# Cross-attention with a routed feed-forward layer: the rounded relu output written by ScalarE instead of VectorE

**Profiler page.** One profiled execution on the slowest core, in us unless ns is written; L12 is line 12 of the kernel. 1 busy time (PEld: TensorE's weight loads), 2 busy tenths in 40 slices (PEclk: granted clock), 3 DMA queues, 4 the chain that ended last, 5 costly groups with the idle time before them and its releaser, 6 DMA issues.

```text
span 679.5 us, 12226 instructions
## 1 busy us (share of the span) xinstructions
PE 620.1 (91%) x4204; PEld 548.9 (81%) x4204; DVE 553.7 (81%) x1162; ACT 244.0 (36%) x341; POOL 282.6 (42%) x224
## 2 busy tenths in 40 slices
PE   5976889979999989989999999989999999999993
PEld 3775679869879879869979879778888888898793
DVE  4888997997999999997999995976768668768770
ACT  2352332352243252252243242245245235334430
POOL 3364244235136225225136132123675647557471
PEclk9997789998989989997999999999999999999997
DMA  7698100000000000000000000155542551552410
GB/s 248 245 234 196 63 14 20 31 0 31 31 0 31 31 0 31 31 0 31 31 0 31 31 1 32 40 187 218 193 170 101 197 199 56 204 186 98 165 43 13
DMA packets 25782, 58.85 MB, mean 87 GB/s; under 512 B 4704, under 2 KB 16992, under 8 KB 22944
## 3 DMA queue, kind: packets, MB, share of 16 engines
q1 hardware_dynamic: 19568, 44.77, 19.7%
q0 software_dynamic: 4896, 12.87, 5.5%
q10 hardware_dynamic: 1296, 0.93, 0.5%
HBM read 40.27 MB, written 17.60 MB: 85 GB/s over the span
## 4 chain that ended last, share of the span: by engine, by line
PE 58%; DVE 22%; issue 15%; ACT 1%; DMA 1%; DVEq 0%; POOLq 0%; SPq 0%
PE ps L1103 27%; PE ps L1081 10%; DVE hh L733 7%; PE ps L1019 5%; PE ps L1041 4%; DVE SC L654 4%; PE ps L969 3%; DVE Zn L704 3%; DVE hl L735 2%; PE ps L989 2%; PE ps L1002 2%; PE ps L1059 1%; PE ps L950 1%; PE ps L1028 1%; PE ps L1117 1%
## 5 line engine op out<-in xcount | busy, mean ns | idle before, releaser
L488 ACT ACTIVATE hf<-ps,b_cur 128x512 f32<-128x512 f32 (+1 forms) x136 | 91.7, 675 | 180.4 <-PE ps L1081 123.1
L340 POOL TENSOR_TENSOR SC<-SC,mx 128x1024 f32<-128x1024 f32 x32 | 63.2, 1975 | 203.1 <-DVE mx L657 203.1
L735 DVE TENSOR_TENSOR hl<-hf,hh 128x512 fp32r<-128x512 f32 (+1 forms) x136 | 129.0, 949 | 4.7
L1103 PE MATMUL ps<-odd_w2h,hh 128*128 128x256 f32 x384 | 110.3, 287 | 6.1 <-DVE hl L735 6.1
L1103 PE MATMUL ps<-odd_w2h,hl 128*128 128x256 f32 x384 | 107.9, 281 | 0.0
L1103 PE MATMUL ps<-odd_w2l,hh 128*128 128x256 f32 x384 | 107.8, 281 | 0.0
L733 DVE CAST hh<-hf 128x512 fp32r<-128x512 f32 (+1 forms) x136 | 73.5, 541 | 29.9 <-ACT hf L488 29.8
L1103 PEld LDWEIGHTS ps<-odd_w2h,hh 128*128 128x128 f32 x384 | 72.5, 189 | 8.5 <-issue 4.5
L1019 PEld LDWEIGHTS ps<-vcur,PT 128*128 128x128 f32 x512 | 65.3, 204 | 15.6 <-issue 12.0
L1019 PE MATMUL ps<-vcur,PT 128*128 128x34 f32 x512 | 66.5, 288 | 8.7 <-DVE slot_i L722 8.6
L1103 PEld LDWEIGHTS ps<-odd_w2l,hh 128*128 128x128 f32 x384 | 72.5, 189 | 0.3
(11 more groups left out here) (179 smaller groups left out, 1332.1 us busy)
## 6 DMA issues: line engine op xcount, KB each, us to landing
stage<-in_L_ffn_w_dram SPq DMA_DIRECT2D x18, 1024.0 KB, 5.8
sorted_rows<-fill SPq DMA_DIRECT2D x1, 4626.0 KB, 26.1
shared_region<-sorted_rows SPq DMA_DIRECT2D x9, 514.0 KB, 6.2
X<-in_x_dram SPq DMA_DIRECT2D x8, 512.0 KB, 3.8
resid<-X SPq DMA_DIRECT2D x8, 512.0 KB, 2.6
X<-in_L_ffn_w_dram SPq DMA_DIRECT2D x1, 2048.0 KB, 19.0
stage<-in_L_ffn_sw_dram SPq DMA_DIRECT2D x2, 1024.0 KB, 6.1
crow_cur<-crow SPq DMA_DIRECT2D x9, 128.0 KB, 2.0
```

The source lines that it names most:

```text
L340: g.tensor_tensor(sc, sc, mx[:, i % 2, :].unsqueeze(2).broadcast_to([P, H, KEYS]), ALU.subtract).then_inc(s["p_sub"], 1)
L488: a.activation(hf[:, c % 2, 0:n], ps[:, up_bank(c, routed), 0:n], ACT.Relu, bias=b1_cur[:, c:c + 1]).then_inc(s["a_hf"], 1)
L735: v.tensor_tensor(hl[:, c, 0:n], hf[:, c % 2, 0:n], hh[:, c, 0:n].bitcast(F32), ALU.subtract).then_inc(s["v_hl"], 1)
L1103: last = T.matmul(banks[d % len(banks)][:, 0:C], hid[:, c, P * d:P * d + P], at[kind][:, c, :], start=(n == 0), stop=(n == 3 * HC - 1))
```

**Starting point.**

| | before |
|---|---|
| time, median of 3 runs | 681.64 us (677.95 to 684.22) |
| span of the profiled execution | 679.5 us |
| busy: TensorE, VectorE | 620.1 us (91%), 553.7 us (81%) |
| busy: GpSimd (POOL), ScalarE | 282.6 us (42%), 244.0 us (36%) |
| mean granted TensorE clock, whole span | 0.956 |
| granted clock in 60 us windows from 90 to 390 us (attention loop) | 0.94, 0.91, 0.97, 0.94, 0.97 |
| granted clock in 40 us windows from 440 to 640 us (routed tiles) | 1.00 in each |
| `hf` on ScalarE, L488, x136: min / median / max | 474 / 688 / 700 ns |
| cast to `hh` on VectorE, L733, x136 | 282 / 420 / 2498 ns |
| subtraction to `hl` on VectorE, L735, x136 | 425 / 693 / 2776 ns |
| chain that ended last | PE 58%, DVE 22%, issue 15% |

**Computes.**

```python
x = x + xattn(layernorm(x), ctx, ctx, mask)          # 16 heads, D = 16, 64 keys, softmax, @ WO + bO
z = layernorm(x).reshape(4096, 256)
top1 = argmax(softmax(z @ gate_w.T))                  # one of 2 experts
masked = z[None] * one_hot(top1).T[:, :, None]        # (2, 4096, 256)
h = relu(einsum('end,edh->enh', masked, w1) + b1)     # hidden 1024
routing = (einsum('enh,ehd->end', h, w2) + b2).sum(0)
shared = relu(z @ sw1 + sb1) @ sw2 + sb2              # hidden 1024
out = x + (routing + shared)
```

**Modification.** ScalarE runs the same relu twice on each up-projection bank: once into `hf` (fp32), once into `hh` (fp32r, rounded on the write). VectorE keeps only the subtraction, which now waits for both. Every wait of TensorE and of the bias load for "the bank has been read" now waits for the second pass (`a_hh`).

```diff
             def hidden(f, c, routed=False, n=S):
                 act.wait_ge(s["t_up"], f * 8 + c + 1)
                 if c >= 2:
                     act.wait_ge(s["v_hl"], f * 8 + c - 1)
                 a.activation(hf[:, c % 2, 0:n], ps[:, up_bank(c, routed), 0:n], ACT.Relu, bias=b1_cur[:, c:c + 1]).then_inc(s["a_hf"], 1)
+                a.activation(hh[:, c, 0:n], ps[:, up_bank(c, routed), 0:n], ACT.Relu, bias=b1_cur[:, c:c + 1]).then_inc(s["a_hh"], 1)
...
-            def hidden_split(f, c, n=S):
+            def hidden_low(f, c, n=S):
                 dve.wait_ge(s["a_hf"], f * 8 + c + 1)
-                v.tensor_copy(hh[:, c, 0:n], hf[:, c % 2, 0:n]).then_inc(s["v_hh"], 1)
-                dve.wait_ge(s["v_hh"], f * 8 + c + 1)
+                dve.wait_ge(s["a_hh"], f * 8 + c + 1)
                 v.tensor_tensor(hl[:, c, 0:n], hf[:, c % 2, 0:n], hh[:, c, 0:n].bitcast(F32), ALU.subtract).then_inc(s["v_hl"], 1)
...
             def up(f, c, at=odd_w, routed=False, width=S):
                 if c == 0:
                     pe.wait_ge(s["a_x2h"], f * 2 + 2)
                 if routed:
-                    pe.wait_ge(s["a_hf"], f * 8 + (c - 3))
+                    pe.wait_ge(s["a_hh"], f * 8 + (c - 3))
...
                 elif c >= 2:
-                    pe.wait_ge(s["a_hf"], f * 8 + c - 1)
+                    pe.wait_ge(s["a_hh"], f * 8 + c - 1)
```

More of the change, by code:

```diff
@@ L177, in attention_and_routed_ffn @@
             p_ident p_dmask p_tabs p_fill p_vz p_kb p_xb p_sub p_rowid p_ids p_rgc p_sel0 p_wl
-            v_ctxT v_kT v_vb v_tok v_tokr v_cvec v_cap v_rb1 v_crow v_st1 v_mv1 v_rs1 v_xh v_min v_max v_x2l v_hh v_hl
+            v_ctxT v_kT v_vb v_tok v_tokr v_cvec v_cap v_rb1 v_crow v_st1 v_mv1 v_rs1 v_xh v_min v_max v_x2l v_hl
             v_rec v_zn v_y v_x1 v_st2 v_mv2 v_rs2 v_row v_gate v_sel v_sa v_sb v_slot v_rsum v_R v_exp
             v_expi v_w1l v_w2l
-            a_ctxT a_rbc a_wqo v_wqo v_xTl v_qTl v_ZTl a_xT a_qT a_exp a_PT a_ZT a_x2h a_hf a_w1h a_w2h
+            a_ctxT a_rbc a_wqo v_wqo v_xTl v_qTl v_ZTl a_xT a_qT a_exp a_PT a_ZT a_x2h a_hf a_hh a_w1h a_w2h
             t_ctx t_k t_v t_const t_T1 t_q t_s t_PT t_z t_ZT t_wo t_rank t_T2 t_up t_down""".split()
@@ L256, in routed_in @@
                 sp.dma_start(crow_cur[:], crow[:, bass.ds(e, 1), :].rearrange("p e c -> p (e c)")).then_inc(s["d_crow"], 16)
-                sp.wait_ge(s["a_hf"], t * 8 + 8 * B)
+                sp.wait_ge(s["a_hh"], t * 8 + 8 * B)
                 sp.dma_start(b1_cur[:], b1_c[:, bass.ds(e, 1), :].rearrange("p e j -> p (e j)")).then_inc(s["d_b1"], 16)
@@ L758, in attention @@
                 if not first:
-                    hidden_split(f, 0)
-                    hidden_split(f, 1)
+                    hidden_low(f, 0)
+                    hidden_low(f, 1)
                     gate(f, 0)
@@ L763, in attention @@
                 if not first:
-                    hidden_split(f, 2)
+                    hidden_low(f, 2)
                     gate(f, 1)
@@ L768, in attention @@
                 if not first:
-                    hidden_split(f, 3)
+                    hidden_low(f, 3)
                 masked_max(b, 3, first)
                 if not first:
-                    hidden_split(f, 4)
+                    hidden_low(f, 4)
                     slots(f)
-                    hidden_split(f, 5)
+                    hidden_low(f, 5)
                 normalise(b, 1)
@@ L778, in attention @@
                 if not first:
-                    hidden_split(f, 6)
+                    hidden_low(f, 6)
                     normalise(b, 2)
@@ L800, in attention @@
                 else:
-                    hidden_split(f, 7)
+                    hidden_low(f, 7)
                     normalise(b, 3)
@@ L876, in _ @@
             choose(B - 1)
-            hidden_split(B - 1, 0)
-            hidden_split(B - 1, 1)
+            hidden_low(B - 1, 0)
+            hidden_low(B - 1, 1)
             slots(B - 1)
-            hidden_split(B - 1, 2)
+            hidden_low(B - 1, 2)
             def step(k):
@@ L905, in _ @@
             for c in range(3, HC):
-                hidden_split(B - 1, c)
+                hidden_low(B - 1, c)
             shared_out(B - 1, 0)
@@ L920, in routed @@
                 for c in range(HC):
-                    hidden_split(t + B, c, HALF if last else S)
+                    hidden_low(t + B, c, HALF if last else S)
                 if not last:
@@ L1092, in down @@
                     else:
-                        pe.wait_ge(s["a_hf"], f * 8 + 5 + d)
+                        pe.wait_ge(s["a_hh"], f * 8 + 5 + d)
                 elif d >= 2:
@@ L1096, in down @@
                 else:
-                    pe.wait_ge(s["a_hf"], f * 8 + 7 + d)
+                    pe.wait_ge(s["a_hh"], f * 8 + 7 + d)
                 n = 0
```

**Forecast.** TensorE was taken to set the end, running behind VectorE in the attention loop. The terms -12 - 10 - 7 + 2 + 2 gave -25 us, so 657 us, 8 times in 10 between 641 and 676 us.

**Outcome.** Faster: a run takes 2.6% less time than it did.

| | before | after |
|---|---|---|
| time, median | 682.93 us (677.95 to 684.63, 4 runs) | 663.61 us (663.19 to 664.38, 4 runs) |
| ratio, 95% interval | | 0.9743 (0.969 to 0.9797) |
| span of the profiled execution | 679.5 us | 661.4 us |

A forecast was written before the change was run, and what follows sets the result against it.

The forecast's parts named there:

- The collision with Pool goes away with the cast: Attention loop: without the cast VectorE's subtraction starts before Pool's, taking 0.69 not 2.27 us; 3 to 5 us per iteration leave.
- 12 of 16.6 us of TensorE's waits in the loop come back: Attention loop: of TensorE's waits for the slot computation (8.6 us) and the normalisation (8.0 us), 12 us are saved.
- 10 us from a clock that no longer drops: Value products after the slot wait: 3.00 us at a lowered clock against 1.94 elsewhere; 10 us saved over seven iterations.
- 7 of 8.8 us in the routed stage: Routed stage: of TensorE's 8.8 us wait for the low halves of the hidden layer, 7 us are saved.
- Plus 2 us for the half tile: Half tile at the end: ScalarE's two passes of 0.47 us each do not fit, costing 2 us.
- plus 2 us for banks released later: Attention loop: the second pass releases a bank 0.7 us later, costing 2 us.
- The other way, 697 us: Attention loop: second passes ahead of probability copies delay value products, 19 us in all, nothing recovered; any slower result: 0.08.

**Why the prediction had the sign and the place right, and the size of its terms less so.**

The prediction was 657 us (641 to 676), 25 us saved; measured were 663.6 us, 19.3 us saved. Its main claim held: in the attention loop TensorE waits for VectorE, whose chain of operations ends, once per iteration, in the table slots of a block's tokens (`slot_i`). The main cause of the outcome is that the five casts per iteration that stood ahead of the slot indices left VectorE's chain, which became 2.0 us shorter in six of the seven iterations and 1.4 us in the first. With the second ScalarE pass for those 35 casts alone, the kernel took 0.9708 of the time before; with it for the other 101 casts alone, 1.001; with the full change 0.9743. A kernel that only drops the casts, without ScalarE's pass, was not run.

The terms, one by one:

- *The collision with Pool goes away with the cast, so 3 to 5 us per iteration leave VectorE's chain.* This step failed. Without the cast the subtraction does start ahead of Pool's (0.68 us instead of 2.27), but the next operations with two SBUF operands are held in its place: a product for the expert's choice (2.13 us instead of 0.41) and a 4-element product of the slot computation, `slotB` (1.79 us instead of 0.15). Of 4.7 us in collisions per iteration 3.6 remain, and VectorE now waits 1.3 us per iteration for ScalarE's second pass. The chain lost 2.0 us.
- *12 of 16.6 us of TensorE's waits in the loop come back.* The loop's stretches up to `slot_i` shortened by 13.4 us, which is what the chain lost. That the sum was near is luck: the chain lost 2.0 us per iteration, not 3 to 5, and the step from 16.6 to 12 has no working. Of the two waits in it, that for the normalised values (`Zn`) went from 8.0 to 0.2 us. That for `slot_i` kept its sum (8.6 and 8.5 us), because before it was cut short in four of the seven iterations, to 0.5 to 0.8 us, by a clock drop just ahead that made TensorE late; in the other three it was 2.1 us, and after the change it is 1.2 us in all seven.
- *10 us from a clock that no longer drops.* It gave 4.9 us in the profiled pair. This term was mis-sized. The prediction took the slow value products (probabilities times values) of one iteration for the rule, and the two durations that it names, 3.00 and 1.94 us, would give 7.4 us over seven iterations, not 10. Before, the clock dropped behind `slot_i` in only three of seven iterations (3.2 us each). In the fourth iteration, for one, it dropped ahead of `slot_i` (0.93), hidden under VectorE's chain, and the stretch behind ran at full clock in 26.3 us, where there was nothing to win. After, three shorter drops, of 1.6 us each, remain.
- *7 of 8.8 us in the routed stage.* The wait for the low halves of the hidden layer fell to 3.5 us, but of the 8.8 us before 2.5 us belonged to the last shared block, and the seven routed tiles gained 2.6 us. This term was mis-sized too. The stage ahead of them lost 2.4 us: TensorE now waits 2.0 us there for the sorted rows from DRAM, and its clock is 0.96 instead of 1.00. With the second pass for all but the 35 casts, the routed tiles gained 3.5 us, the stages around them lost 3.2, and the time was unchanged (ratio 1.001).
- *Plus 2 us for the half tile, plus 2 us for banks released later.* The last stage, in which the half tile lies, grew by 1.0 us; TensorE's matmuls waited for a bank once there, 0.7 us. In the loop only its weight loads did, 0.4 us per iteration, and ahead of `slot_i`, where VectorE's chain sets the time. Both terms were set too high.
- *The other way, 697 us: ScalarE's second passes delay the value products 0.69 us four times per iteration.* It didn't come. (By its own terms it would be 701 us: 19 us on 681.6.) With ScalarE's pass added and VectorE's casts kept, TensorE's matmuls waited 2.0 us in all for the copies of the probabilities. That kernel still took 1.4% longer than before. The stretches up to `slot_i` kept their length, and those behind it grew by 6.4 us in the profiled pair, as the clock dropped behind `slot_i` in all seven iterations in place of three. So the order of ScalarE's work was not the reason; why the clock drops there each time stays open. Whether the full change pays something for ScalarE's pass isn't shown either: in it the clock drops behind `slot_i` in three iterations, and for a shorter time.

Against the 18.1 us between the two profiled spans the sum was 7 us too hopeful: the clock term was too large by 5 us, the routed term, with what was given back ahead of the tiles, by 7; the two terms of plus 2 us were too large by 3 and the loop's part up to `slot_i` too small by 1.4, which worked the other way.

The Trainium skill, SBUF — State Buffer, section "Who interferes with whom", says that a VectorE instruction with two SBUF inputs contends with a GpSimd instruction that reads SBUF, that one with at most one SBUF input outside the two-port modes does not, and that issue order decides who is blocked. The traces agree: beside Pool's subtraction the product of two SBUF tiles took 1.79 us, and the operation on PSUM and one SBUF tile 0.15 us; a subtraction that started 0.16 us earlier than Pool's took 0.68 us, one that started 0.28 us later 2.27 us.

The Trainium skill, Perfetto Trace Analysis, section "Optimizing Scalar/DVE Operations", says that work may be moved to ScalarE where VectorE is saturated. By this case's windows VectorE was busy 322.6 of 358.7 us in the loop, and there the move paid; in the seven routed tiles it was busy 127.6 of 171.2 us, and there 2.6 us were gained. Within the loop the busy share is not all: the 35 casts ahead of `slot_i` gave the gain.

**What to carry to other kernels.**

Before moving work off a busy engine, find the one result of it that another engine waits for, and count only the operations ahead of that result: here 35 of 136 casts, one part in four, carried the whole gain. An operation that was held by a collision hands the collision to the next one that can be held; ask which that is and whether it stands nearer to the critical result. A wait that a trace charges to one result is worth its time only if no other result of the same engine comes due right behind it: when the slot computation was reordered so that `slot_i` was no longer held beside Pool, its wait of 8.5 us vanished, and the loop gained 0.8 us.

**What the runs showed of the hardware.**

- An operation on 4 elements per partition took 1.79 us because Pool's subtraction of 1024 elements ran beside it; moved behind `slot_i`, an update of 5 elements took 1.80 us in its place. Here a small operation was no less exposed than a large one.
- A drop of TensorE's granted clock had a price only by where it fell: at 0.93 ahead of `slot_i` the stretch took 23.89 us, at 1.00 it took 23.88 us; behind `slot_i` 0.88 took 29.54 us and 1.00 took 26.33 us. The clock has two levels, 1.2 and 2.4 GHz, so 0.88 is the mean of a stretch that had both.
- In the loop Pool's subtraction took 1.91 us where each of VectorE's operations beside it read PSUM, 2.02 us where a cast had started 0.16 us ahead of it and VectorE's subtraction 0.28 us behind it, and 2.28 us where that subtraction had started 0.16 us ahead of it. So Pool lost at most 0.37 us to a collision, and VectorE's subtraction 1.58 us.
